# The recurrence in runs of 16, as one TensorE loop of two lanes, with operands moved by DMA and multiplies on GpSimd

**Trace summary.** The page is one execution under the profiler, slowest core; times in us unless marked ns, Lnnn a source line. Parts: engine busy times, 40 slices in busy tenths (PEclk is TensorE's granted clock), DMA queues, the critical chain, the costliest instruction groups (busy, mean ns, idle before and its releaser), DMA issues. The chain is left out here.

```text
span 207.1 us, 9554 instructions; the slowest of 8 cores (203.9 to 207.1 us)
## 1 busy us (share of the span) xinstructions
PE 140.3 (68%) x4164; PEld 128.6 (62%) x4164; DVE 143.9 (70%) x457; ACT 98.2 (47%) x284; POOL 49.2 (24%) x115
## 2 busy tenths in 40 slices
PE   0297399759455345455346458799988599788993
PEld 0096299649345345355345456799977589676983
DVE  1347399999466727387706736756899889999665
ACT  2222868966255233356116112184555175636970
POOL 2320000442102002451001415350252126121300
PEclk9999969966655555555555555555999969999999
DMA  3998000000000000000000000000000000000000
GB/s 91 274 305 303 21 0 8 3 3 3 8 3 8 3 3 6 3 3 6 3 3 6 3 3 6 5 3 5 3 0 5 13 0 0 13 4 0 2 16 13
DMA packets 2937, 6.01 MB, mean 29 GB/s; under 512 B 968, under 2 KB 2128, under 8 KB 2640
## 3 DMA queue, kind: packets, MB, share of 16 engines
q1 hardware_dynamic: 2464, 5.34, 8.3%
q10 hardware_dynamic: 432, 0.07, 0.2%
HBM read 5.14 MB, written 0.26 MB: 26 GB/s over the span
## 5 line engine op out<-in xcount | busy, mean ns | idle before, releaser
L1235 PE MATMUL ps<-gates,turned 32*32 32x17 f32 x3584 | 52.5, 205 | 42.6 <-issue 39.6
L1235 PEld LDWEIGHTS ps<-gates,turned 32*32 32x32 f32 x3584 | 48.8, 143 | 46.9 <-issue 42.3
L1281 PE MATMUL ps<-h2t,gu_sb 128*128 128x128 f32 x256 | 38.4, 307 | 0.6 <-ACT sg L482 0.4
L447 ACT ACTIVATE gates<-ps 128x136 f32<-128x136 f32 x48 | 13.7, 286 | 50.0 <-PE ps L1235 50.0
L1281 PEld LDWEIGHTS ps<-h2t,gu_sb 128*128 128x128 f32 x256 | 35.2, 218 | 1.7 <-ACT sg L482 1.3
L311 POOL TENSOR_TENSOR gates<-gates,u_sb 128x8 f32<-128x8 f32 x48 | 14.0, 293 | 73.9 <-ACT gates L447 73.7
L691 DVE STREAM_TRANSPOSE turned<-pad 128x768 f32<-128x768 f32 (+1 forms) x16 | 17.5, 1103 | 17.5 <-ACT pad L440 17.5
L478 ACT ACTIVATE up<-ps,bgu 128x128 f32<-128x128 f32 x64 | 20.5, 381 | 17.1 <-DVE hid L803 9.8
L1293 PE MATMUL ps<-dn_sb,hid 128*128 128x128 f32 x128 | 20.1, 291 | 3.5 <-DVE hid L803 1.8
L482 ACT ACTIVATE sg<-ps,bgu 128x128 f32<-128x128 f32 x64 | 20.8, 394 | 0.0
L1293 PEld LDWEIGHTS ps<-dn_sb,hid 128*128 128x128 f32 x128 | 16.7, 196 | 5.7 <-DVE hid L803 3.2
(11 more groups left out here) (100 smaller groups left out, 186.5 us busy)
## 6 DMA issues: line engine op xcount, KB each, us to landing
gu_sb<-gu SPq DMA_DIRECT2D x1, 2048.0 KB, 13.1
wl_sb<-wl SPq DMA_DIRECT2D x3, 384.0 KB, 6.8
dn_sb<-dn SPq DMA_DIRECT2D x1, 1024.0 KB
sg<-wmod SPq DMA_DIRECT2D x1, 256.0 KB, 8.1
out<-res SPq DMA_DIRECT2D x4, 64.0 KB, 1.6
x_sb<-x SPq DMA_DIRECT2D x1, 192.0 KB, 4.2
sg<-wmod SPq DMA_DIRECT2D x1, 128.0 KB, 3.6
cst_sb<-cst ACTq DMA_DIRECT2D x1, 65.0 KB, 4.0
```

The source lines that it names most:

```text
L447: nc.scalar.activation(gates_of(h)[:, :, l, :], step_bank(k), ACT.Copy).then_inc(step_ok, 1)
L1235: last = nc.tensor.matmul(step_bank(k)[rows, c, :], turned[rows, h, c, l - 1, :], left_of[rows, c, l - 1, :], start=True, stop=True)
L1281: last = nc.tensor.matmul(bank[:, q * P:(q + 1) * P], gu[:, e, q * P:(q + 1) * P], h2t[:, m % 2, :], start=True, stop=True)
```

**Starting point.**

| what | value |
|---|---|
| time, median of 3 runs | 210.78 us (209.9 to 213.75) |
| span of the profiled execution, slowest core | 207.1 us (cores 203.9 to 207.1) |
| busy TensorE / VectorE / ScalarE / GpSimd | 140.3 / 143.9 / 98.2 / 49.2 us |
| TensorE busy in the recurrence's units | 52.5 us, 3584 records |
| TensorE idle on "issue" before these | 39.6 us |
| granted clock, 70 to 130 us | 0.50 |
| granted clock, 170 to 207 us | 1.00 |

**Computes.**

```python
sa, ca, ga, sb, cb, gb = six rows of silu(c) @ wmod     # ga, gb: |.| raised to at least 0.25
h = layernorm(x) * (1 + ca) + sa
# mixer: 8 heads of 16
hn = rmsnorm(h) * norm_w
v = (hn @ W_v.T).reshape(T, 8, 16)
gates = softmax((hn @ W_a.T).reshape(T, 8, 16, 17), axis=-1)
a0, A = gates[..., 0], gates[..., 1:]
for t in range(T):                                      # per head: a 16x16 matrix times the state
    state = A[t] @ state + a0[t] * v[t]
    ys[t] = state
x = x + ga * (h + ys @ W_out.T)
# mixture of 8 experts, top 4, all computed densely
h = layernorm(x) * (1 + cb) + sb
w = softmax of the top 4 of (h @ router.T + bias), scattered to 8 columns
act = (clip(up, -7, 7) + 1) * min(gate, 7) * sigmoid(1.702 * min(gate, 7))
x = x + gb * sum_e w[e] * (act_e @ down_e.T + bias_e)
```

**Modification.** Runs have 16 rows, as two halves of 8; the even lane makes the first half of each run of a chunk, the odd lane the second. Each lane has seven units a chunk, and a "pair" unit joins both halves: 60 units. A unit's matrices and its input column lie in one of three slots a lane, filled by a DMA from SBUF to SBUF (`fetch`); its other factor lies beside it, filled by ScalarE's copy of the last product. The input term is added by four identity matmuls into the same PSUM tile. A second DMA (`keep`) takes the factors back to the gates. The first 27 steps of both lanes are one TensorE loop of six bodies and nine passes. All logits are made ahead of it, all experts behind it. GpSimd takes over the products with the run starts (`fill_terms`), the clamps, late reciprocals, the gates' signs, and multiplies the output gates into the projection, the residual and the down weights. VectorE scans 32 run ends rather than 64; it adds the up bias of eight experts. The order of all engines is new.

```diff
-RUN = 8
-PART = 64
+RUN = 16
+HALF = 64
+RUNS = P // RUN
+DEPTH = RUN // 2
+LEVELS = DEPTH - 1
+SLOTS = 3
+LOOPED = 27
...
+            def fetch(n, x):
+                c, l = LANES[x][n]
...
+                if n >= SLOTS:
+                    sp.wait_ge(step_ps[x], n - SLOTS + 1)
+                sp.dma_start(slot[:, n % SLOTS, x, :], matrices).then_inc(slot_full[n % SLOTS][x], 16)
+
+            def keep(c, x, l):
+                n = step_of(c, x, l + 1)
+                sp.wait_ge(step_ps[x], n + 1)
+                sp.dma_start(gates_of(2 * c + x)[:, l, :, :].rearrange("p r k -> p (r k)"), factor[:, n % SLOTS, x, :]
+                             ).then_inc(kept[n % SLOTS][x], 16)
...
-            def add_inputs(h, l):
-                pool.wait_ge(step_ok, UNIT_AT[h, l] + 1)
-                pool.wait_ge(u_ok, 2 * (h + 1))
-                g, u = gates_of(h), runs_of(u_sb, h)
-                nc.gpsimd.tensor_tensor(g[:, :, l, 0], g[:, :, l, 0], u[:, :, l], ALU.add).then_inc(step_u_ok, 1)
...
+            def fold_dn(k):
...
+                part = dn[:, 2 * k:2 * k + 2, :, :].rearrange("p e q d -> p (e q) d")
+                nc.gpsimd.tensor_tensor(part, part, gb_alpha[:, :].unsqueeze(1).broadcast_to([P, 2 * KI, D]), ALU.mult
+                                        ).then_inc(dn_ok, 1)
...
+            def fill_terms(c, x):
...
+                nc.gpsimd.tensor_tensor(terms[:, x, 0:n, :, :], gates_of(2 * c + x)[:, 0:n, :, :],
+                                      chosen[:, x, :, :].unsqueeze(1).broadcast_to([P, n, RUNS, M1]), ALU.mult
+                                      ).then_inc(terms_ok[x], 1)
...
+            def clamp_up(m, e):
...
+                nc.gpsimd.tensor_scalar(up[:, k % NB, :], up[:, k % NB, :], 1.0 + LIMIT, 1.0 - LIMIT, ALU.min, ALU.max
+                                        ).then_inc(clamp_ok, 1)
...
+            def step_out(c, x, l):
+                n, to = step_of(c, x, l), step_of(c, x, l + 1)
+                act.wait_ge(step_ps[x], n + 1)
+                if keeps_before(x, to):
+                    act.wait_ge(kept[to % SLOTS][x], 16 * keeps_before(x, to))
...
+                nc.scalar.activation(factor[:, to % SLOTS, x, :].rearrange("p (r k) -> p r k", k=M1), step_bank(x, n), ACT.Copy
+                                     ).then_inc(factor_ok[to % SLOTS][x], 1)
...
+            def product(out, inputs, matrix, factors):
+                for q in range(QUADS):
+                    rows = slice(q * PAD, (q + 1) * PAD)
+                    nc.tensor.matmul(out[rows, :, 0], ident[rows, rows], inputs[rows, :], start=True, stop=False,
+                                     skip_group_check=True)
+                for r in range(RUNS):
+                    for q in range(QUADS):
+                        rows = slice(q * PAD, (q + 1) * PAD)
+                        last = nc.tensor.matmul(out[rows, r, :], matrix[rows, r, :], factors[rows, r, :], start=False, stop=True,
+                                                skip_group_check=True)
+                return last
...
+            def looped():
...
+                pe.wait_ge(lg_ok, NQ * (NCH - 1))
+                pe.wait_ge(v_ok, NCH)
+                with pe.Fori(0, LOOPED // SLOTS):
+                    for s in range(SLOTS):
+                        for x in (0, 1):
+                            pe.wait_ge(slot_full[s][x], 16)
+                            pe.sem_clear(slot_full[s][x])
+                            pe.wait_ge(factor_ok[s][x], 1)
+                            pe.sem_clear(factor_ok[s][x])
+                            unit(s, x)
```

More of the change, by code:

```diff
@@ L49 @@
 NB = 3
-UNITS = [
[5 rows of a table removed]
-]
[L59 to L75, removed]
@@ L76, with lane @@
-RING_AT = {job: k for k, job in enumerate(RING)}
-RING_BANKS = (5, 6, 4)
+SLOTS = 3
+def lane(x):
+    units = []
+    for c in range(NCH):
+        for l in range(1, LEVELS + 1):
+            units.append((c, l))
+            if l == SLOTS and c and c % 2 != x:
+                units.append(("pair", c - 1))
+    return units + [None] * (1 - x) + [None, ("pair", NCH - 1)] * x
+LANES = (lane(0), lane(1))
+STEP_OF = {(x,) + unit: n for x in (0, 1) for n, unit in enumerate(LANES[x]) if unit}
+LOOPED = 27
@@ new lines, in step_of, with pair_step, units_done, keeps_before @@
+def step_of(c, x, l):
+    return STEP_OF[x, c, l]
+def pair_step(c):
+    return STEP_OF[c % 2, "pair", c]
+def units_done(x, n):
+    return sum(1 for unit in LANES[x][:n + 1] if unit)
+def keeps_before(x, n):
+    return sum(1 for m in range(n % SLOTS, n, SLOTS) if LANES[x][m][0] != "pair" and LANES[x][m][1] > 1)
+UP_ON_DVE = (1, 5, 9, 13, 17, 21, 25, 29)
+JOBS = [
+    ("logits", 1, 0, 5), ("logits", 1, 1, 6), ("logits", 1, 2, 5), ("logits", 1, 3, 6), ("logits", 1, 4, 5),
+    ("logits", 2, 0, 0), ("logits", 2, 1, 1), ("logits", 2, 2, 2), ("logits", 2, 3, 3), ("logits", 2, 4, 4),
+    ("logits", 3, 0, 6), ("logits", 3, 1, 5), ("logits", 3, 2, 0), ("logits", 3, 3, 1), ("logits", 3, 4, 2),
+    ("expert", 0, 0, 3), ("expert", 0, 1, 4), ("expert", 0, 2, 0), ("expert", 0, 3, 1), ("expert", 0, 4, 2),
+    ("expert", 0, 5, 3), ("expert", 0, 6, 4), ("down", 0, 0, 0), ("down", 0, 1, 1), ("down", 0, 2, 2),
+    ("expert", 0, 7, 3), ("down", 0, 3, 0), ("down", 0, 4, 1), ("down", 0, 5, 4), ("down", 0, 6, 2),
+    ("down", 0, 7, 0), ("expert", 1, 0, 3), ("expert", 1, 1, 1), ("expert", 1, 2, 4), ("expert", 1, 3, 5),
+    ("expert", 1, 4, 6), ("expert", 1, 5, 2), ("down", 1, 0, 3), ("down", 1, 1, 1), ("down", 1, 2, 4),
+    ("expert", 1, 6, 0), ("expert", 1, 7, 5), ("down", 1, 3, 3), ("down", 1, 4, 1), ("down", 1, 5, 4),
+    ("expert", 2, 0, 6), ("expert", 2, 1, 2), ("expert", 2, 2, 0), ("down", 1, 6, 3), ("down", 1, 7, 1),
+    ("expert", 2, 3, 4), ("expert", 2, 4, 5), ("expert", 2, 5, 6), ("down", 2, 0, 2), ("down", 2, 1, 3),
+    ("down", 2, 2, 1), ("expert", 2, 6, 0), ("down", 2, 3, 4), ("expert", 2, 7, 2), ("down", 2, 4, 3),
+    ("down", 2, 5, 5), ("expert", 3, 0, 1), ("expert", 3, 1, 6), ("expert", 3, 2, 4), ("down", 2, 6, 0),
+    ("expert", 3, 3, 3), ("down", 2, 7, 5), ("expert", 3, 4, 2), ("expert", 3, 5, 1), ("down", 3, 0, 6),
+    ("expert", 3, 6, 0), ("down", 3, 1, 4), ("down", 3, 2, 5), ("expert", 3, 7, 3), ("down", 3, 3, 2),
+    ("down", 3, 4, 1), ("down", 3, 5, 0), ("down", 3, 6, 6), ("down", 3, 7, 4),
+]
@@ L80, in build_program @@
+BANK_OF = {job[:3]: job[3] for job in JOBS}
+BEFORE = {}
+for at, job in enumerate(JOBS):
+    BEFORE[job[:3]] = next((other[:3] for other in reversed(JOBS[:at]) if other[3] == job[3]), None)
+C_EVEN, C_ODD = P, P + 1
+NCST = P + 2
 def build_program(nc):
@@ L241, in build_program, with kept_all @@
         combt_ps, combt_ok, b_ps, bias_ok = sem("combt_ps"), sem("combt_ok"), sem("b_ps"), sem("bias_ok")
[L242 to L246, removed]
+        gu_ps, sg_ok, up_ok, late_up_ok, clamp_ok = sem("gu_ps"), sem("sg_ok"), sem("up_ok"), sem("late_up_ok"), sem("clamp_ok")
+        hid_ok, dn_ps, acc_ok, out_st = sem("hid_ok"), sem("dn_ps"), sem("acc_ok"), sem("out_st")
+        RANK, WEIGH, SIGNS, RIGHT = 4, 4, 6, 3
         GROUPS = [(0, 1), (1, NCH)]
-        WARM = (5, 11, 3)
+        def kept_all(engine, c, x):
+            end = step_of(c, x, LEVELS)
+            for n in range(end - SLOTS + 1, end + 1):
+                engine.wait_ge(kept[n % SLOTS][x], 16 * (keeps_before(x, n) + 1))
         block = ctx.enter_context(nc.Block())
@@ new lines, in _ @@
+            fetch(1, 0)
+            fetch(2, 0)
+            fetch(0, 1)
+            fetch(1, 1)
+            fetch(2, 1)
+            fetch(3, 0)
+            fetch(3, 1)
+            keep(0, 0, 1)
+            fetch(4, 0)
+            keep(0, 1, 1)
+            fetch(4, 1)
+            keep(0, 0, 2)
+            fetch(5, 0)
+            keep(0, 1, 2)
+            fetch(5, 1)
+            keep(0, 0, 3)
+            fetch(6, 0)
+            keep(0, 1, 3)
+            fetch(6, 1)
+            keep(0, 0, 4)
@@ new lines, in _ @@
+            fetch(7, 0)
+            keep(0, 1, 4)
+            fetch(7, 1)
+            keep(0, 0, 5)
+            fetch(8, 0)
+            keep(0, 1, 5)
+            fetch(8, 1)
+            keep(0, 0, 6)
+            fetch(9, 0)
+            keep(0, 1, 6)
+            fetch(9, 1)
+            fetch(10, 1)
+            fetch(10, 0)
+            fetch(11, 0)
+            keep(1, 0, 1)
+            fetch(11, 1)
+            keep(1, 1, 1)
+            keep(1, 0, 2)
+            fetch(12, 0)
+            keep(1, 1, 2)
@@ new lines, in _ @@
+            fetch(12, 1)
+            fetch(13, 0)
+            fetch(13, 1)
+            keep(1, 1, 3)
+            fetch(14, 0)
+            keep(1, 0, 3)
+            fetch(14, 1)
+            keep(1, 1, 4)
+            keep(1, 0, 4)
+            fetch(15, 0)
+            keep(1, 1, 5)
+            fetch(15, 1)
+            fetch(16, 0)
+            keep(1, 0, 5)
+            fetch(16, 1)
+            keep(1, 1, 6)
+            fetch(17, 0)
```

(436 more changed lines are left out.)

1086 lines of the change are left out of this document (506 added, 580 removed), and 5 rows, old and new, of the table UNITS.

**Predicted.** It took the arrival of TensorE's instructions as the bound. The loop runs from 48 to near 106 us, late units and routing add some 8 us, experts 74 us: span 188 us, time about 190 us, range 173 to 214 us.

**After the run.** New time over old: 1.125, so slower.

The changed kernel took 237.26 us (235.98 to 242.21), the kernel before 210.41 us beside it: a ratio of 1.125, 95% interval 1.117 to 1.132. It is slower by an eighth, where a tenth less was forecast.

A forecast was written before the change was run, and what follows sets the result against it.

The forecast's parts named there:

- relief on VectorE against clamps on slow GpSimd: From the experts' start to the end: VectorE's savings and GpSimd's added clamps were set against each other, keeping 74 us.
- a mild case: In the loop: in-order DMA fills or GpSimd's multiplies set the pace, for 205 to 215 us; no separate chance given.
- That TensorE was held by its instructions: In the units: TensorE idles about 2 us per 127 matmul records, 39.6 us in 22 waits; a resident loop body removes them.
- The strongest rival of the forecast: TensorE's loop: body of about 860 instructions refetched each pass, 54 units take 120 us, time about 250 us; slower overall 0.18.
- A unit of 1.07 us: TensorE's loop: four more identity matmuls, 36 for 32, raise a unit's work from 0.95 to 1.07 us.
- The loop's start and length: TensorE's loop: begins near 48 us after all logits, 54 units at 1.07 us take 58 us, ends near 106 us.
- the experts' term: From the experts' start near 114 us, not 133.26, to the end: 74 us, kept from the kernel before.
- the 8 us forecast: Between loop and experts: three late units and the routing take some 8 us, as 9.4 us from first projection to first expert.

The follow-up runs named there:

- run 127: Not a run label: "run" is a verb here; in the kernel before, 127 matmuls and as many weight loads run between two waits of 1.8 us on average.

**Why the prediction was wrong.**

The forecast was 190 us with a range of 173 to 214 us; the time is 237.26 us, and the sign is wrong.

- **The step that failed: GpSimd's new work was not priced.** The late reciprocals moved from VectorE (0.55 us each) to GpSimd as a power with exponent -1. The sum has no term for them; GpSimd appears only as "relief on VectorE against clamps on slow GpSimd", and in a mild case of 205 to 215 us. They are the main cause of the outcome: one power on 128 x 64 takes 10.55 us, six take 63.2 us, and VectorE waited 55.3 us for them. ScalarE's copies stood behind VectorE, and TensorE waited 57.3 us for the copies, against 10.9 us with the powers gone. With the reciprocals back on VectorE, and nothing else changed, the kernel took 187.6 us rather than 236.7 us; with the six powers alone put into the kernel before, this took 257.52 us rather than 209.7 us. With three of the six the changed kernel took 214.12 us.
- **The price could be read in the profile before.** The same operation, a power, ran there on GpSimd with other exponents: 128 x 1 in 0.56 to 0.62 us, 128 x 8 in 1.66 us.

```profile
L333 POOL TENSOR_TENSOR rex<-euler,rdl 128x8 f32<-128x8 f32 x4 | 6.6, 1658 | 2.6 <-DVE top L764 2.6
...
L287 POOL TENSOR_TENSOR rs<-ve,minus_half 128x1 f32<-128x1 f32 x5 | 3.1, 620 | 0.4
...
L287 POOL TENSOR_TENSOR rms<-me,minus_half 128x1 f32<-128x1 f32 x1 | 0.6, 564 | 0.1
```

From 0.56 us that is (1.66 - 0.56) / 7 = 0.157 us for each further column, and 0.56 + 63 x 0.157 = 10.5 us for 64 columns; from 0.62 us it is 10.0 us; 10.55 us was measured. Rows too cheap to stand among the costliest groups held the answer.
- **That TensorE was held by its instructions was right.** Before, 39.6 us of the units' time were waits on "issue"; in the loop of the changed kernel there is none, and 1.8 us behind it. With the reciprocals on VectorE, the kernel with the loop written out took 244.33 us against 187.6 us with the loop, and fetched 39 packets of instructions against 12. The strongest rival of the forecast, a body of six units that is fetched again on each pass (about 250 us), did not come about; the measured 237 us, near as it is, has another cause. The Trainium skill, "Runtime: NRT & Kernel Launch", section "Instruction fetch mechanics", gives TensorE's instruction memory as 128 KiB, 2048 instructions, filled in blocks of 256. The body has 6 x 144 = 864 matmuls and weight loads; that it isn't fetched again agrees. The same section calls the cost of crossing a block mostly hidden. The kernel before differs: it has 22 waits of 1.8 us on average, and between two of them run 127 matmuls and as many weight loads, about one block.
- **A unit of 1.07 us was right**: 1.00 us was measured within a pass of the loop and 1.37 us once a pass, which makes 1.06 us on average, at the same granted clock of 0.50 as before.
- **The loop's start and length were off, and the experts' term too.** The forecast had the loop run from 48 to 106 us. Without the powers the first unit starts at 37.0 us. But the loop was starved until 59 us, with seven units in 22 us, while VectorE was busy 19.86 of the 20 us from 40 to 60 us. The other 47 units took 53.5 us, 1.14 us each, and it ended at 112.6 us. Behind the loop lie six units, four of them ahead of the first expert, where the forecast had three; with the routing they took 8.7 us, near the 8 us forecast. From the first expert to the end it took 186.9 - 121.3 = 65.6 us, not the 74 us carried over, with VectorE busy 44.9 us in that stretch against 60.6 us before. The 7 us lost (first expert at 121.3 us, not 114) and the 8 us won nearly cancel: that the kernel without powers came so near 190 us is in part luck.
- **The mild rivals** (DMA fills or GpSimd's multiplies pace the loop, 205 to 215 us) did not come about: with the powers gone and all of this work in place the kernel took 187.6 us. Some cost remains possible: ScalarE waits 18.3 us for factors to be kept, and from 60 to 100 us TensorE is busy 37.5 of 40 us beside that; VectorE waits 8.4 us for GpSimd's products with the run starts. What either wait costs was not tested.

**What to carry to other kernels.**

When work moves to another engine, price each moved operation by its function and its width, from any row of that function on that engine, however small: a slope over two narrow rows is enough. Ask next what stands behind it in every engine's fixed order; a wait named for a short copy can be the tail of a chain that begins two engines away. A loop on TensorE is worth much where "issue" waits come at even distances in unrolled code, as long as its body is not fetched again on each pass: here 56.7 us of 244.33 us.

**What the runs showed of the hardware.**

- GpSimd's power costs about 0.16 us a column of 128 float32 values ((10.55 - 1.66) / 56 between 8 and 64 columns); its plain multiply of 128 x 512 took 1.26 us, 2.5 ns a column. So a column of the power costs some 60 times one of the multiply. The Trainium skill, "GPSIMD Engine Reference", section 3.1, gives about 2.6 cycles an element for a two-input elementwise operation, an estimate of 2.2 ns at the 1.2 GHz that the section counts with; the multiply is near that, the power is not, and for it the measured rows decide.
- TensorE repeated a body of 864 matmuls and weight loads nine times with no instruction fetch that shows as a wait after the first pass: 12 packets in all, against 39 with the same instructions written out. From the last unit of a pass to the first of the next it took 1.37 us rather than 1.00 us; what the 0.37 us are was not tested.
- The granted clock stayed at 0.50 in the loop, also when TensorE was busy 19.1 of 20 us with them (60 to 80 us with the reciprocals on VectorE), and was 0.84 from 120 to 140 us, where the wide matmuls of the experts run.
